# Query placing for two head pairs per stationary, its table built by GpSimd, and a new order of loads in a gated cross-attention and expert kernel

**Profiler page.** How to read it: one execution, slowest core, us unless ns; L and a number is a source line. 1 busy time by engine, 2 the same in 40 slices (tenths; PEclk the granted TensorE clock), 3 DMA queues, 4 the chain that set the end, 5 groups by cost and what they waited for, 6 DMA issues and landing times.

```text
span 94.3 us, 2622 instructions; the slowest of 8 cores (91.6 to 94.3 us)
## 1 busy us (share of the span) xinstructions
PE 78.8 (84%) x1074; PEld 59.8 (63%) x1074; DVE 68.6 (73%) x152; ACT 55.2 (59%) x100; POOL 50.6 (54%) x42
## 2 busy tenths in 40 slices
PE   5978969929597669999999999979988279999940
PEld 5855848717494336666656666757768269897830
DVE  4623969819866699979987999392846969797961
ACT  5105792508769575797499967973850029996000
POOL 7200385912940079999499992979399600445000
PEclk9999999999999999999999999999999999999999
DMA  1998657999999999997551562500000000000000
GB/s 46 143 281 178 170 85 219 286 209 210 302 248 200 196 276 201 196 253 213 182 196 33 202 207 42 203 0 0 7 0 0 7 0 0 0 7 0 0 0 24
DMA packets 5492, 11.84 MB, mean 126 GB/s; under 512 B 609, under 2 KB 2881, under 8 KB 5482
## 3 DMA queue, kind: packets, MB, share of 16 engines
q1 hardware_dynamic: 5338, 11.62, 50.8%
q10 hardware_dynamic: 144, 0.07, 0.3%
HBM read 7.79 MB, written 0.06 MB: 83 GB/s over the span
## 4 chain that ended last, share of the span: by engine, by line
PE 41%; DMA 28%; DVE 11%; SPq 8%; issue 5%; ACT 3%; POOL 2%; DVEq 0%; ACTq 0%
DMA w_raw<-in_w 16%; PE pv L551 8%; DMA keys<-k_pair 8%; PE st L533 6%; PE st L653 6%; PE ring L502 4%; DMA ctx_in<-in_ctx 4%; PE ring L670 4%; SPq L266 3%; PE st L417 3%; DVE ln_z L702 2%; POOL k_pair L948 2%; PE pv L670 2%; PE misc L670 2%; SPq L282 1%
## 5 line engine op out<-in xcount | busy, mean ns | idle before, releaser
L771 DVE TENSOR_REDUCE max_part<-ring 112x1 f32<-112x512 f32 (+1 forms) x48 | 31.3, 677 | 7.3 <-PE ring L502 7.1
L381 ACT ACTIVATE probs<-st 128x896 f32<-128x896 f32 x24 | 21.8, 916 | 7.8 <-PE st L533 7.6
L502 PE MATMUL ring<-keys,qrs 121*112 121x512 f16 (+1 forms) x48 | 18.8, 397 | 4.4 <-DMA keys<-k_pair 2.9
L976 POOL TENSOR_TENSOR w_pair<-w_raw,w_pair 128x1024 f16<-128x1024 f32 x9 | 19.2, 2131 | 0.7
L551 PE MATMUL pv<-probs,v_ext 128*32 128x112 f32 (+1 forms) x384 | 14.2, 265 | 0.7 <-DVE sums L788 0.7
L533 PE MATMUL st<-qrs,keys 121*128 121x112 f16 x192 | 13.5, 213 | 0.6 <-ACT qrs L370 0.4
L533 PEld LDWEIGHTS st<-qrs,keys 121*128 121x128 f16 x192 | 11.3, 100 | 3.8 <-issue 1.0
L974 POOL CAST w_pair<-w_raw 128x1024 f16<-128x1024 f32 x9 | 9.7, 1080 | 5.7 <-DVE w_raw L817 4.0
L502 PEld LDWEIGHTS ring<-keys,qrs 121*112 121x112 f16 x48 | 6.1, 128 | 9.2 <-DMA keys<-k_pair 3.7
L551 PEld LDWEIGHTS pv<-probs,v_ext 128*32 128x32 f32 (+1 forms) x384 | 8.6, 109 | 4.5 <-issue 3.2
L933 POOL COPY keys<-keys 57x3000 f16<-57x3000 f16 x2 | 5.4, 2681 | 8.2 <-DVE keys L743 8.1
(11 more groups left out here) (134 smaller groups left out, 115.5 us busy)
## 6 DMA issues: line engine op xcount, KB each, us to landing
w_raw<-in_w SPq DMA_DIRECT2D x9, 512.0 KB, 6.0
keys<-k_pair SPq DMA_DIRECT2D x4, 375.0 KB, 7.0
keys<-k_pair SPq DMA_DIRECT2D x8, 128.0 KB, 4.7
mask_raw<-in_mask SPq DMA_DIRECT2D x2, 375.0 KB, 7.4
ctx_in<-in_ctx SPq DMA_DIRECT2D x1, 750.0 KB, 7.0
keys<-keys SPq DMA_DIRECT2D x1, 750.0 KB, 13.8
ctx_in<-in_ctx SPq DMA_DIRECT2D x2, 256.0 KB, 4.9
keys<-k_pair SPq DMA_DIRECT2D x4, 119.0 KB, 7.7
```

The lines of the kernel that those rows point to most:

```text
L381: nc.scalar.activation(probs[:, u % NPROB, :, :], st[:, u % 2, :, 0:UW], ACT.Exp).then_inc(s["exps_done"], 1)
L502: nc.tensor.matmul(ring[0:QW, g % 2, 0:width(c)], qrs[0:ROWS, b, p, :, :].rearrange("r h q -> r (h q)"), keys[0:ROWS, b, p, chunk(c)], sta ...
L771: nc.vector.tensor_reduce(max_part[:, b * PAIRS + p, c:c + 1], ring[0:QW, g % 2, 0:width(c)], AX.X, ALU.max).then_inc(s["max_read"], 1)
L976: nc.gpsimd.tensor_tensor(w_pair[:, e, :, 1, :], w, w_pair[:, e, :, 0, :], ALU.subtract).then_inc(s["w_split"], 1)
```

**Old kernel.**

| quantity | value |
|---|---|
| time, median of 3 (range) | 97.73 us (97.15 to 98.63) |
| the profiled execution's own time | 96.55 us |
| span of the slowest core / of the others | 94.3 us / 91.6 to 94.2 us |
| granted TensorE clock, slowest core / all cores | 1.000 / 0.954 to 1.000 |
| TensorE, VectorE, ScalarE, GpSimd busy | 84%, 73%, 59%, 54% |
| DMA busy share, 15.5 to 30.9 us / 30.9 to 46.2 us | 1.04 / 0.96 |
| DMA rate there | 249 / 223 GB/s |
| TensorE busy, 46.2 to 67.2 us | 20.10 of 21.00 us |
| ScalarE busy, 46.2 to 67.2 us | 17.21 of 21.00 us |

**Computes.**

```python
# x (16,56,128), ctx (16,1500,128), mask (16,56,1500); 16 heads of width 8
x = x + tanh(g_xattn) * cross_attention(layernorm(x), ctx, ctx, mask)
x = x + tanh(g_ffn) * ffn(layernorm(x))

def cross_attention(query, key, value, mask):
    q, k, v = query @ qw.T + qb, key @ kw.T + kb, value @ vw.T + vb     # split into 16 heads
    scores = where(mask == 0, -1e9, (q * 8 ** -0.5) @ k.T)
    return merge(softmax(scores) @ v) @ ow.T + ob

def ffn(x):                      # 8 experts, top 2 by sigmoid score, and one shared expert
    eo = gelu(x @ up_w[e] + up_b[e]) @ down_w[e] + down_b[e]            # 128 -> 512 -> 128, each e
    out = 0.1 * (shared_expert(x) + sum_e w[:, e] * eo[e])
    return out / (max(abs(out)) + 1e-6)
```

**Patch.** The table `place_q` gets 128 columns for each selection, so that one matmul places the query terms of two pairs (8 matmuls with 128 columns of stationary in place of 16 with 64). GpSimd builds it in two copies in place of one by ScalarE, and makes `ident_half`; the high half of the queries moves from ScalarE to VectorE. ScalarE stores the placed queries in four operations in place of two. The mask of element 0 is loaded ahead of the second context chunk and turned into its rows ahead of the layer norm's turned copy. In the queue, the second context goes behind the second chunk's placements, the second mask behind the third's; the second weights go ahead of the keys of element 1, and the third ahead of the copies of its mask. ScalarE scales seven weights in place of five, at other units. VectorE makes the rows of the second mask after chunk 9 in place of 7, and the "any key" rows of element 1 are made ahead of the first unit.

```diff
@@ -29,7 +29,7 @@
 PD = 2 * DH
 NTERM = 4
 MROW = NTERM * PD
-SEL_COLS = 2 * PAIRS + PAIRS * MROW
+SEL_COLS = 2 * PAIRS + 2 * PAIRS * MROW
 ONEROW = 96
 QSPLIT = ONEROW - MROW
 NR = S + 1
@@ -53,7 +53,7 @@
 RSQRT_SEED = float(0x5f375a86 - 0x40000000 - 0x00400000)
 EPS = 1e-5
 LO_BY_POOL = (1, 3, 5)
-SCALE_AFTER = (1, 4, 7, 9, 12)
+SCALE_AFTER = (3, 5, 7, 9, 11, 13, 15)
 BESIDE_TWICE = (0, 7, 8, 9)
 NPROB = 3
 NDOWN = 4
@@ -238,7 +238,6 @@
             by_pool = sum(i < e for i in LO_BY_POOL)
             return (s["hid_lo_by_pool"], by_pool + 1) if e in LO_BY_POOL else (s["hid_lo_done"], e + 1 - by_pool)
 
-        any_bank = (pv[:, 0:S], misc[:, UW:UW + S])
 
         def down_bank(e):
             return (ring[:, 0, :], ring[:, 1, :], misc[:, :], pv[:, :])[e % NDOWN][:, 0:D]
@@ -252,8 +251,8 @@
             sp.dma_start(ctx_in[:, 0, 0:CH], d["ctx"][0, :, 0:CH]).then_inc(ctx0_loaded[0], 16)
             sp.dma_start(early[:, FIRST_COLS:EARLY_COLS],
                          d["early"][:, FIRST_COLS:EARLY_COLS]).then_inc(s["early_loaded"], 16)
+            sp.dma_start(mask_raw[MROW:P, 0, :], d["mask"][0, :, :]).then_inc(mask_loaded[0], 16)
             sp.dma_start(ctx_in[:, 0, chunk(1)], d["ctx"][0, :, chunk(1)]).then_inc(ctx0_loaded[1], 16)
-            sp.dma_start(mask_raw[MROW:P, 0, :], d["mask"][0, :, :]).then_inc(mask_loaded[0], 16)
             sp.dma_start(ctx_in[:, 0, chunk(2)], d["ctx"][0, :, chunk(2)]).then_inc(ctx0_loaded[2], 16)
             sp.dma_start(w_v, d["w_v"]).then_inc(s["wv_loaded"], 16)
 
@@ -269,24 +268,25 @@
             for c in range(NCH):
                 for r in (0, 2, 1, 3):
                     place_keys(c, r)
-                if c == 0:
+                if c == 1:
                     sp.dma_start(ctx_in[:, 1, 0:NK], d["ctx"][1, :, :]).then_inc(ctx1_loaded, 16)
-                if c == 1:
+                if c == 2:
                     sp.dma_start(mask_raw[MROW:P, 1, :], d["mask"][1, :, :]).then_inc(mask_loaded[1], 16)
 
             sp.dma_start(late[:, :], d["late"]).then_inc(s["late_loaded"], 16)
             load_weights(0)
+            load_weights(1)
             for part in range(2):
                 sp.wait_ge(s["k1_lo_made" if part else "k1_hi_made"], NCH)
                 for r in (part, part + 2):
                     sp.dma_start(keys[r:MROW:NTERM, 1, :, 0:NK], k_pair[:, 1, part, :]).then_inc(k1_placed, 16)
 
-            load_weights(1)
+            load_weights(2)
             sp.wait_ge(s["mask1_made"], 1)
             sp.dma_start(keys[MROW:P, 1, HP:PAIRS, 0:NK],
                          keys[MROW:P, 1, 0:1, 0:NK].to_broadcast([MPAD, HP, NK])).then_inc(s["mask1_rest"], 16)
             sp.dma_start(pick_down[:, :, :], d["pick_down"]).then_inc(s["picks_loaded"], 16)
-            for e in range(2, NE):
+            for e in range(3, NE):
                 if e >= STAGED:
                     sp.wait_ge(s["w_split"], e - STAGED + 1)
                 load_weights(e)
@@ -307,16 +307,6 @@
 
             act.wait_ge(s["first_loaded"], 16)
             store_k0_hi(0)
-            act.wait_ge(s["early_loaded"], 16)
-            act.wait_ge(s["place_zeroed"], 1)
-            nc.scalar.activation(
-                place_q[:, 2 * PAIRS:].rearrange("m (i r q) -> m i r q", r=NTERM, q=PAIRS)[:, :, 0:2, :],
-                ident.rearrange("m (i q) -> m i q", q=PAIRS).unsqueeze(2).to_broadcast([P, P // PAIRS, 2, PAIRS]),
-                ACT.Copy).then_inc(s["place_made"], 1)
-            act.wait_ge(s["q_scaled"], 1)
-            nc.scalar.activation(q_pair[:, 0, :], q_raw[:, :], ACT.Copy).then_inc(s["q_hi_done"], 1)
-            nc.scalar.activation(ident_half[:, :], ident, ACT.Copy).then_inc(s["ident_made"], 1)
-
             def store_v(b, c):
                 act.wait_ge(s["v_made"], NCH * b + c + 1)
                 act.wait_ge(s["v_set"], 2)
@@ -345,11 +335,13 @@
 
             def store_queries(f):
                 act.wait_ge(s["queries_placed"], f + 1)
-                nc.scalar.activation(queries[0:MROW, HP * f:HP * (f + 1), :, :].rearrange("r p b q -> r (p b q)"),
-                                     ring[0:MROW, f, 0:UW], ACT.Copy).then_inc(s["queries_stored"], 1)
-
+                for side in range(2):
+                    nc.scalar.activation(queries[0:MROW, HP * f + side:HP * (f + 1):2, :, :].rearrange("r p b q -> r p (b q)"),
+                                         ring[MROW * side:MROW * (side + 1), f, 0:2 * T].rearrange("r (p t) -> r p t", p=2),
+                                         ACT.Copy).then_inc(s["queries_stored"], 1)
+
+            count_masked(0, HP - 1)
             store_k0_hi(1)
-            count_masked(0, HP - 1)
             store_queries(0)
             store_queries(1)
             store_k0_hi(2)
@@ -357,10 +349,9 @@
                 store_v(0, c)
             for c in range(NCH):
                 store_k1(c)
-            for c in range(NCH - 1):
+            count_masked(1, 1)
+            for c in range(NCH):
                 store_v(1, c)
-            count_masked(1, 1)
-            store_v(1, NCH - 1)
             nc.scalar.activation(tanh_g[:, :], gates[0:T, :], ACT.Tanh).then_inc(s["gates_tanh"], 1)
 
             def copy_max(k):
@@ -434,8 +425,8 @@
                 if b == 0:
                     pe.wait_ge(s["ones_set"], 1)
                 else:
-                    pe.wait_ge(s["k1_stored"], 2)
-                nc.tensor.matmul(any_bank[b], ones_h[MROW:ROWS, :], any_row[MROW:ROWS, b, :],
+                    pe.wait_ge(s["any_done"], b)
+                nc.tensor.matmul(pv[:, 0:S], ones_h[MROW:ROWS, :], any_row[MROW:ROWS, b, :],
                                  start=True, stop=True).then_inc(s["any_spread"], 1)
 
             def fold_bias():
@@ -458,15 +449,15 @@
             pe.wait_ge(ctx0_loaded[1], 16)
             make_k(0, 1, k0_bank[1])
 
-            pe.wait_ge(s["place_made"], 1)
+            pe.wait_ge(s["place_made"], 2)
             pe.wait_ge(s["q_lo_done"], 1)
-            for p in range(PAIRS):
+            for q in range(HP):
                 for part in range(2):
-                    at = p + 2 * PAIRS * (1 - part)
-                    mm = nc.tensor.matmul(ring[0:MROW, p // HP, T * (p % HP):T * (p % HP + 1)],
-                                          place_q[:, at:at + PAIRS * (MROW - 1) + 1:PAIRS], q_pair[:, part, :],
+                    at = 2 * q + 2 * PAIRS * (1 - part)
+                    mm = nc.tensor.matmul(ring[:, q // 2, T * (q % 2):T * (q % 2 + 1)],
+                                          place_q[:, at:at + PAIRS * (P - 1) + 1:PAIRS], q_pair[:, part, :],
                                           start=(part == 0), stop=(part == 1))
-                if p % HP == HP - 1:
+                if q % 2:
                     mm.then_inc(s["queries_placed"], 1)
             pe.wait_ge(ctx0_loaded[2], 16)
             make_k(0, 2, k0_bank[2])
@@ -494,7 +485,7 @@
                     pe.wait_ge(mask1_copied, 1)
                     pe.wait_ge(s["mask_counted"], B)
                 if g == 1:
-                    pe.wait_ge(s["queries_stored"], 2)
+                    pe.wait_ge(s["queries_stored"], 4)
                 if g == HP - 1:
                     pe.wait_ge(s["mask_counted"], 1)
                 if g >= 2:
@@ -541,6 +532,8 @@
                 k, jj = divmod(u, UNITS)
                 b, f = divmod(k, 2)
                 pe.wait_ge(s["exps_done"], u + 1)
+                if u == 0:
+                    pe.wait_ge(s["any_done"], B)
                 if k and jj == 0:
                     pe.wait_ge(s["pv_summed"], k)
                 for i in range(2):
@@ -601,9 +594,8 @@
                     beside(i)
                     i += 1
                 if g == HALF_CHUNKS - 1:
-                    pe.wait_ge(s["any_done"], 1)
-                    keep_clock(4, pv)
                     turn_max(0)
+                    spread_any(1)
             pe.wait_ge(s["v_stored"], NCH * B)
             keep_clock(4, st[:, 1, 1, :])
             g = HALF_CHUNKS + 2
@@ -621,8 +613,6 @@
                         g += 1
                     if i == 0 and u >= 2:
                         weigh_values(u - 2)
-                if u == 0:
-                    spread_any(1)
                 if u % UNITS == UNITS - 2 and u // UNITS + 1 < 2 * B:
                     turn_max(u // UNITS + 1)
             weigh_values(2 * B * UNITS - 2)
@@ -718,15 +708,14 @@
             def make_any(b):
                 dve.wait_ge(s["any_spread"], b + 1)
                 nc.vector.scalar_tensor_tensor(out=any_key[:, b, :, :],
-                                               in0=any_bank[b].unsqueeze(1).to_broadcast([P, 2, S]), scalar=1.0,
+                                               in0=pv[:, 0:S].unsqueeze(1).to_broadcast([P, 2, S]), scalar=1.0,
                                                in1=halves, op0=ALU.min, op1=ALU.mult).then_inc(s["any_done"], 1)
 
+            dve.wait_ge(mask_loaded[0], 16)
```

(49 more changed lines are left out.)

**Predicted.** Up to about 46 us the kernel was taken as bound by its one full DMA queue, behind that by busy TensorE. The sum was 97.73 - 1.2 + 0.3, about 96.8 us, range 95.2 to 98.8 us.

**After the run.** Slower: a run takes 5.9% more time than it did.

The changed kernel is slower: 103.43 us against 97.69 us (medians of the same session), a ratio of 1.059 with a 95% interval of 1.052 to 1.066. The range given was 95.2 to 98.8 us. Executions in which one half of the chip ran longer at a lower clock, or that took over 1.5% more than the fastest of their kernel, are left out of every ratio here, but not out of the medians.

What follows compares the result with a forecast made beforehand.

Steps and rivals of the forecast that it cites:

- Chunk 4 one microsecond earlier: Score chunk 4 on TensorE was to start about 1 us earlier, with the second key chunk landing ahead of the 750 KB context.
- wait for the context: TensorE, in order, makes element 1's first keys between score chunks 3 and 4 and waits for the context behind the same bytes.
- VectorE's wait for the count: Ahead of chunk 11 VectorE waits for ScalarE's mask count (1.45 us), giving back most of the gain of the third chunk's wait.
- The first mask ahead of the turned copy: On VectorE the earlier mask operation (0.94 us) was to hold up the turned copy and so the queries.
- the wait for the third chunk's placements: TensorE's 1.02 us wait for the third key chunk's placements was expected to go.
- the wait for weights: Third weights load ahead of the 750 KB mask copy, so their wait goes; before, ScalarE idled 1.37 us ahead of the scaling.
- wait for the fourth weights: Fourth weights keep the bytes ahead of them, landing at about 47.2 us; ScalarE wants them after unit 9.
- The placing matmuls: On TensorE, halving the placing matmuls was to save about 1 us.
- The other side: Second context issued later, queue dry between 11 and 14 us, later landings slip: about 99 us; slower by over 2%, chance 0.14.
- stall of chunk 24: Slower case: keys of element 1 arrive 512 KB later (2.1 us at 249 GB/s) and stall chunk 24.
- delay of Exp by ScalarE's added scalings: Slower case: ScalarE's extra scalings delay Exp, one of the terms toward about 99 us.

**Why the prediction was wrong.**

**The main cause.** The second context's load, issued 5.0 us later, and a new wait of VectorE ahead of the first maxima made the kernel slower. Before, the second batch element's context (750 KB) was issued behind the first chunk's key placements, at 10.59 us in the median core. In the changed kernel it goes behind the second chunk's, at 15.57 us. TensorE works in order and makes the first keys from it between score chunks 3 and 4, so it stood idle for 3.67 us on the slowest core; chunk 4 came 3.8 us later than before, and at a granted clock of 0.53 in the six microseconds behind the wait another 1.1 us were lost by chunk 8. The second cause, about as large, is that VectorE waited for ScalarE's count of masked keys ahead of chunk 11: from chunk 11 to the merged maxima 4.2 us in place of 1.1. With the context's load alone put back the median was 100.87 us, with VectorE's part alone 100.59 us, in place of 103.43. With the two undone together the ratio to the kernel before fell from 1.059 to 1.018 (1.009 to 1.026).

**Chunk 4 one microsecond earlier: this step failed.** Score chunk 4 is the first that reads the second key chunk; it came at 23.61 us in place of 19.79 (medians of the cores). The prediction saw that TensorE would wait for the context, and reckoned its landing by the bytes ahead of it in a full queue. In the changed kernel the queue is not full then: the DMA busy share between 10 and 16 us was 0.34 to 0.55 over the cores, where before it was 0.62 to 1.08. From issue to landing the context took 6.8 us, before 7.0 (slowest cores): what counted is when it was issued, and SyncE issues in order. The context had to wait for VectorE's low half of the second chunk, at 13.59 us in place of 10.98. The order of loads alone, in the kernel before, moved chunk 4 by 2.2 us and took the time to 99.45 us (ratio 1.018). Put back in the changed kernel it brought chunk 4 from 23.61 to 21.43 us; its five executions took 98.3 to 102.5 us. Of the 3.8 us, 1.6 are left. With the context alone put back TensorE still waits ahead of chunk 4, up to 2.16 us, for the placements of the second key chunk behind its late low half; with VectorE's part and the first mask put back too it waits for nothing there, but chunk 0 starts 1.3 us later than before. The waits that the change was to remove were also smaller than the prediction took them: ahead of chunk 4 TensorE waited 1.89 us on the slowest core of before, and under 0.7 us on five of the eight.

**The granted clock: left out.** The prediction named the wait for the context, but not what follows it. With 36 filler matmuls in front of the same wait the clock stayed at 1.00, chunks 4 to 8 took 2.98 us in place of 4.96, and the kernel took 101.97 us in place of 103.43. Part of that may be chunk 4 itself, 0.25 us earlier in that execution, and the intervals of the two ratios overlap a little. Only 1.1 us of the 2.0 show against the kernel before, as its wait of 1.02 us for the third key chunk's placements is gone. A third stretch at 0.54, behind the 3.55 us in which TensorE waited for the maxima, was not tested by itself.

**VectorE's wait for the count: seen, and too small.** ScalarE's count of masked keys, ahead of chunk 11, was named as giving back most of one gained microsecond. It cost 3.1 us between chunk 11 and the maxima, and 2.9 points of the ratio when this part of VectorE's program alone was put back (100.59 us). It has three parts in a row: the mask operation (1.20 us, ahead of two reads), ScalarE's 1.45 us and its accumulator read, and an any-key operation of 1.28 us. The last took 0.25 us in the kernel before, with no copy of GpSimd's beside it.

**The first mask ahead of the turned copy: seen, priced at its own 0.94 us.** The layer norm's turned copy, from which the queries are made, now stands behind the mask's operation. VectorE first waits for the mask to land, 3.87 us on the slowest core, and the turned copy came at 9.31 in place of 7.23 us. Put back alone it brought nothing (104.56 us). Put back together with the context and VectorE's part it took the ratio from 1.018 to 0.999; with intervals that overlap a little (1.009 to 1.026, 0.987 to 1.010), that is likely rather than settled, and by which wait it acts stays open.

**Held: the wait for the third chunk's placements, the wait for weights.** Neither is left. ScalarE's seven scalings waited for no load, where the one of before idled 1.37 us. From the first Exp to the end the changed kernel takes 61.75 us in place of 63.72. The expected wait for the fourth weights never came: they landed at 49.7 us, later than the 47.2 us of the forecast, but unit 9, behind which ScalarE wants them, had its Exp only at 53.9 us (medians of the cores). The forecast gave back 0.3 us in this part; it gained 2.0 us, which were swallowed by a first Exp that came 8.5 us later, where about 1 us earlier was expected.

**The placing matmuls.** Sixteen took 2.08 us, eight take 0.94: about the 1 us that was reckoned, and of no use while the queries and the context come later.

**The other side** was named by its mechanism, the second context issued later into a queue that runs dry, with about 99 us. Its number lies near the 99.45 us of the order alone in part by luck: of its other terms, no stall of chunk 24 for the keys of element 1 and no delay of Exp by ScalarE's added scalings shows in the trace. The late low half, the clock and the count made it 103.4.

**What to carry to other kernels.**

A load's place in an in-order queue is priced by the wait in front of it as well as by the bytes: a load that needs nothing, put behind one that waits for an engine, inherits that wait, and the queue's busy share in just that stretch, looked at after the change and on every core, says whether bytes or issue decide. Look for the fixed place in an engine's program where the load is consumed, and add to the wait the lower clock that follows. When an operation moves forward on an engine, what it waits for moves with it: price the whole chain behind it (here mask, count, rows), not its duration.

**What the runs showed of the hardware.**

A VectorE operation that began during a GpSimd copy ended with that copy. The cast of the queries' high half took 1.21 us in the changed kernel, where GpSimd copied mask rows, and 0.22 us where it did not (first mask put back). In the changed kernel, VectorE:

```profile
11.77 1.21 DVE L732 CAST q_pair<-q_raw 128x112 f16<-128x112 f32 x1
...
34.54 1.28 DVE L705 TENSOR_SCALAR any_row<-early,masked 57x56 f16<-57x56 f32 x1 [0.92 <-ACT keys L328]
```

and GpSimd:

```profile
10.22 2.69 POOL L936 COPY keys<-keys 57x3000 f16<-57x3000 f16 x1 [2.96 <-DVE keys L715]
...
33.09 2.68 POOL L956 COPY keys<-keys 57x3000 f16<-57x3000 f16 x1 [0.95 <-DVE keys L797]
```

The copies end at 12.91 and 35.77 us, the VectorE operations at 12.98 and 35.82. The other way round, with the first mask put back, GpSimd's copy took 3.46 in place of 2.68 us where a VectorE copy of 0.94 us (11.68 us) had begun 0.03 us before it (11.71 us). The Trainium skill, SBUF — State Buffer, section "Who interferes with whom", states that the two engines share a pair of ports, that copies, casts and scalar operations of VectorE in their fast modes take it, and that whoever comes first holds it for the whole instruction. By that rule the trace agrees in both directions; that these operations ran in such a mode is not shown here.

On the slowest core of the changed kernel the granted clock fell to 0.53 behind 3.67 us without matmuls (and was 0.56 between 10 and 16 us, behind 3.69 us of waiting for the turned copy), and in the kernel with the filler it stayed at 1.00 where they left 1.25 us idle ahead of the same work.
